# GroupNorm statistics on VectorE: one-column operations rewritten with per-partition scalars, and the division by the pixel count folded into the averaging matrix

**Profile.** How to read it: one execution, slowest core, us unless ns; L and a number is a source line. 1 busy time by engine, 2 the same in 40 slices (tenths; PEclk the granted TensorE clock), 3 DMA queues, 4 the chain that set the end, 5 groups by cost and what they waited for, 6 DMA issues and landing times.

```text
span 2252.0 us, 33586 instructions
## 1 busy us (share of the span) xinstructions
PE 2152.1 (96%) x10404; PEld 1078.3 (48%) x10404; DVE 1896.9 (84%) x2578; ACT 1191.4 (53%) x1893; POOL 1609.4 (71%) x770
## 2 busy tenths in 40 slices
PE   5779999999999999999999999999999999999999
PEld 2335454544545454554545445454554545455544
DVE  7998898988889898888999888988888989888621
ACT  6665464654636455463645546465564646545320
POOL 4667787877878777787877778787787878778600
PEclk9999999999999999999999999999999999999999
DMA  4100202011020200101020020202002020000010
GB/s 165 57 1 17 82 26 82 25 53 56 25 83 26 82 27 24 76 33 76 26 82 26 25 84 26 82 25 82 27 25 83 26 82 25 25 26 25 28 39 33
DMA packets 36915, 108.15 MB, mean 48 GB/s; under 512 B 2944, under 2 KB 32224, under 8 KB 32736
## 3 DMA queue, kind: packets, MB, share of 16 engines
q1 hardware_dynamic: 36704, 105.62, 12.3%
HBM read 54.23 MB, written 51.38 MB: 47 GB/s over the span
## 4 chain that ended last, share of the span: by engine, by line
PE 80%; DVE 11%; POOL 4%; issue 3%; DMA 0%; SPq 0%; ACT 0%; DVEq 0%; POOLq 0%; ACTq 0%
PE PS L781 61%; PE PS L756 7%; PE PS L734 6%; PE PS L745 5%; DVE PROD L579 4%; POOL X L337 3%; DVE TMP L530 1%; DVE WZ L598 1%; DVE MSQ L519 1%; DVE PS L579 1%; POOL X L294 1%; DVE X L579 0%; DVE HL L605 0%; DVE X L613 0%; DMA X<-identity_dram 0%
## 5 line engine op out<-in xcount | busy, mean ns | idle before, releaser
L781 PE MATMUL PS<-HL,CW 128*128 128x440 f16 (+2 forms) x8064 | 1727.0, 357 | 2.9 <-DVE X L585 2.9
L337 POOL TENSOR_TENSOR X<-X,PROD 128x896 f32<-128x896 f32 x618 | 1292.1, 2091 | 212.2 <-DVE PROD L585 120.3
L781 PEld LDWEIGHTS PS<-HL,CW 128*128 128x128 f16 x8064 | 781.9, 97 | 811.6 <-issue 45.8
L579 DVE TENSOR_TENSOR PROD<-PS,XN 128x896 f32<-128x896 f32 x784 | 849.6, 1085 | 167.9 <-PE PS L756 143.2
L407 ACT ACTIVATE WH<-PS,B,MASK 96x448 f16<-96x448 f32 x336 | 241.5, 719 | 619.2 <-PE PS L745 618.9
L350 ACT ACTIVATE JUNK_X<-X 128x784 f16<-128x784 f32 (+1 forms) x464 | 411.0, 889 | 10.7 <-POOL X L337 10.7
L337 POOL TENSOR_TENSOR X<-PROD 128x896 f32<-128x896 f32 x103 | 220.0, 2136 | 231.8 <-DVE PROD L579 231.8
L756 PE MATMUL PS<-WZ,SEL 96*128 96x448 f16 x1008 | 359.2, 356 | 7.7 <-DVE PROD L579 2.9
L745 PE MATMUL PS<-T,W 128*96 128x448 f16 x672 | 187.3, 361 | 66.1 <-DVE WZ L598 63.7
L598 DVE SCALAR_TENSOR_TENSOR WZ<-PS,B,WH 96x448 f16<-96x448 f32 x336 | 225.8, 672 | 7.9 <-ACT WH L407 7.9
L613 DVE SCALAR_TENSOR_TENSOR X<-PS,CSC,X 128x448 f32<-128x448 f32 x224 | 150.9, 674 | 96.3 <-PE PS L781 96.3
(11 more groups left out here) (64 smaller groups left out, 769.4 us busy)
## 6 DMA issues: line engine op xcount, KB each, us to landing
out_dram<-X SPq DMA_DIRECT2D x112, 448.0 KB, 2.9
X<-x_dram SPq DMA_DIRECT2D x30, 1568.0 KB, 9.8
X<-x_dram SPq DMA_DIRECT2D x4, 784.0 KB, 6.6
X<-conv_w_dram SPq DMA_DIRECT2D x1, 2304.0 KB, 11.6
W2F<-w2t_dram SPq DMA_DIRECT2D x1, 144.0 KB, 7.5
W<-w1t_dram SPq DMA_DIRECT2D x1, 128.0 KB, 7.9
SEL<-sel_dram SPq DMA_DIRECT2D x1, 72.0 KB, 6.9
GAVG<-group_avg_dram SPq DMA_DIRECT2D x1, 64.0 KB, 8.2
```

The lines of the kernel that those rows point to most:

```text
L337: pool.tensor_tensor(acc, PROD[:, 0, :, :] if k == 1 else acc, PROD[:, k % RING, :, :], ALU.add).then_inc(added, 2 if k == 1 else 1)
L579: ins = dve.tensor_tensor(dst, both, shifted, ALU.mult)
L781: ins = pe.matmul(grid(PS[:, CONV + o, 0:BLK])[:, r0:r1, c0:c1], CW[:, h, t, k, P * o:P * (o + 1)], HL[:, h, ROWS * b + di + r0:ROWS * b + ...
```

**Old kernel.**

| | before |
|---|---|
| time, median of 3 (range) | 2254.61 us (2254.4 to 2254.64) |
| the profiled execution's own time | 2253.83 us |
| its span in the trace | 2252.0 us |
| PE busy | 2152.1 us (96%) |
| DVE busy | 1896.9 us (84%) |
| POOL busy | 1609.4 us (71%) |
| ACT busy | 1191.4 us (53%) |
| PE idle before the matmuls of L745 in the whole span | 66.1 us, of it 63.7 us until DVE's L598 had ended |
| chain that ended last, by engine | PE 80%, DVE 11%, POOL 4%, issue 3% |
| chain that ended last, DVE's L530 and L519 | 1% each |
| granted TensorE clock | 0.989 of full speed |

**Task.**

```python
def _gn(v, G=32, eps=1e-5):                      # v: 16 x 256 x 56 x 56, float32
    g = v.reshape(B_, G, C_ // G, H_, W_)
    m = jnp.mean(g, axis=(2, 3, 4), keepdims=True)
    s = jnp.var(g, axis=(2, 3, 4), keepdims=True)
    return ((g - m) / jnp.sqrt(s + eps)).reshape(v.shape)

# layer 0: per-pixel weights from two 1x1 convolutions, applied to the 3x3 patches
t = relu(bn(einsum('bchw,oc->bohw', gn, w1)))
weight = einsum('bchw,oc->bohw', t, w2) + b2     # 16 groups x 9 taps
x = x + (weight * patches(gn)).sum(taps)
# layer 1: 3x3 convolution 256 -> 256 with weights sign(w) * mean(|w|)
x = x + conv3x3(_gn(x), sign_weights)
```

**Patch.** The step TOT x 1/(KT*PIX) into AGG is gone: the averaging matrix holds 1/(4*KT*PIX) in place of 1/4, and the matmul reads TOT. Five operations with two tensor operands of one column become tensor_scalar operations with one tensor operand, the other operand being read as a per-partition scalar. The counts of the semaphore chain stay as they were.

```diff
@@ channel_stats
-                link(dve.tensor_reduce(TOT[:, kind, :], PART[:, kind, :, 0:pieces], mybir.AxisListType.X, ALU.add),
-                     kind, n * STEPS + 1)
-                dve.tensor_scalar(AGG[:, kind, :], TOT[:, kind, :], 1.0 / (KT * PIX), None, ALU.mult
-                                  ).then_inc(chain[kind], 1)
+                dve.tensor_reduce(TOT[:, kind, :], PART[:, kind, :, 0:pieces], mybir.AxisListType.X, ALU.add
+                                  ).then_inc(chain[kind], 2)
@@ group_variance
-                link(dve.tensor_tensor(MSQ[:, one], GRP[:, kind, 0:1], GRP[:, kind, 0:1], ALU.mult), kind, s + 4)
-                link(dve.tensor_tensor(DIF[:, one], GRP[:, kind, 1:2], MSQ[:, one], ALU.subtract), kind, s + 5)
+                link(dve.tensor_scalar(MSQ[:, one], GRP[:, kind, 0:1], GRP[:, kind, 0:1], None, ALU.mult), kind, s + 4)
+                link(dve.tensor_scalar(DIF[:, one], GRP[:, kind, 1:2], MSQ[:, one], None, ALU.subtract), kind, s + 5)
@@ scale_and_bias
-                link(dve.scalar_tensor_tensor(out=TMP[:, one], in0=RS0[:, one], scalar=RS0[:, one], in1=VAR[:, one],
-                                              op0=ALU.mult, op1=ALU.mult), kind, s + 8)
+                link(dve.tensor_scalar(TMP[:, one], RS0[:, one], RS0[:, one], VAR[:, one], ALU.mult, ALU.mult), kind, s + 8)
                 link(dve.tensor_scalar(MSQ[:, one], TMP[:, one], -0.5, 1.5, ALU.mult, ALU.add), kind, s + 9)
-                link(dve.tensor_tensor(scale, RS0[:, one], MSQ[:, one], ALU.mult), kind, s + 10)
-                link(dve.scalar_tensor_tensor(out=bias, in0=GRP[:, kind, 0:1], scalar=-1.0, in1=scale,
-                                              op0=ALU.mult, op1=ALU.mult), kind, s + 11)
+                link(dve.tensor_scalar(scale, RS0[:, one], MSQ[:, one], None, ALU.mult), kind, s + 10)
+                link(dve.tensor_scalar(bias, GRP[:, kind, 0:1], scale, -1.0, ALU.mult, ALU.mult), kind, s + 11)
                 if kind == 0:
-                    dve.scalar_tensor_tensor(out=BACK[:, parity, 0:1], in0=VAR[:, one], scalar=1.0 / XSCALE, in1=scale,
-                                             op0=ALU.mult, op1=ALU.mult)
+                    dve.tensor_scalar(BACK[:, parity, 0:1], VAR[:, one], scale, 1.0 / XSCALE, ALU.mult, ALU.mult)
@@ group_average
-                pe.matmul(PS[:, HID, STAT], GAVG[:, :], AGG[:, kind, :], start=True, stop=True).then_inc(group_sum[kind], 1)
+                pe.matmul(PS[:, HID, STAT], GAVG[:, :], TOT[:, kind, :], start=True, stop=True).then_inc(group_sum[kind], 1)
@@ host
-        "group_avg_dram": np.kron(np.eye(P // 4), np.full((4, 4), 1 / 4)).astype(np.float32),
+        "group_avg_dram": np.kron(np.eye(P // 4), np.full((4, 4), 1 / (4 * KT * PIX))).astype(np.float32),
```

More of the change, by code:

```diff
@@ L125, in program @@
         TOT = sb("TOT", [P, 2, 2])
-        AGG = sb("AGG", [P, 2, 2])
         GRP = sb("GRP", [P, 2, 2])
```

**After the run.** Faster: a run takes 2.9% less time than it did.

| | before | after |
|---|---|---|
| time, median | 2254.51 us (4 runs, 2253.58 to 2254.64) | 2189.0 us (4 runs, 2188.15 to 2189.74) |
| ratio after / before | | 0.971, 95% interval 0.9693 to 0.9727 |
| span of the profiled execution | 2252.0 us | 2186.9 us |
| DVE busy | 1896.9 us | 1811.8 us |
| PE busy | 2152.1 us | 2131.0 us |

The kernel is 65.5 us faster, 2.9%. The span falls by 65.1 us: 44.0 us of it is idle time of PE, and 21.1 us is busy time of PE, although PE runs the same 10404 matmuls on the same data.

The account below looks back on a forecast made before the run. PE, 96% busy, was taken to bound the kernel; regaining 31 to 35 us of idle time in 14 images and some 3 us in the first was summed to about 35 us less, 2219 us, range 2209 to 2241.

Parts of the forecast that it names:

- That PE bounds the kernel and waits once an image for DVE's weight rows: PE 96% busy; its one steady idle stretch, before the weight-tile matmuls, 35.3 us in 14 images, 2.5 us an image.
- That the three operations wait out GpSimd's additions, two SBUF tensors or two columns being the condition: Kind 0 chain: operations of 1441, 1208 and 903 ns wait for a DVE-POOL port; one-column, one-tensor forms about 0.16 us.
- The case that one-column forms with a per-partition scalar wait as well: One-column forms waiting as before win only the AGG part, about 2243 us; POOL slipping additions between them gives about 2265 us.
- That NORM_UP, the two-column step at the end of the chain, would inherit part of the product's wait: Chain end: NORM_UP reached during POOL's addition, ending about 1162.1 us instead of 1162.85; product brings 0.75 us, not 1.9.
- That PE gains only its idle time: PE takes back only idle time: 2.2 to 2.5 us in 14 images, 31 to 35 us; first image some 3 us.
- The idle term: PE idle time regained: 31 to 35 us over 14 images, and some 3 us in the first image.
- priced it at some 12 us: Removing the AGG step: about 1.2 us a chain; if only this part is won, about 2243 us.

**Why the prediction was wrong.**

**The main cause of the gain.** Three tiny VectorE operations in the chain of each input image's statistics stood waiting for GpSimd's additions. They made TensorE idle for 2.5 us an image, and after 8 of the 13 such stops in steady state the granted clock fell to 0.50. The change takes all three waits away. Trace against trace, 44.0 of the 65.1 us are TensorE idle time. The clock's loss, (1 - granted clock) x length, fell by 17.2 us (24.0 to 6.8), of which 15.1 us lie where TensorE was busy. The rest, 3.9 or 6.0 us of busy time, is not explained and lies within the scatter of the traces. A kernel in which nothing waited for GpSimd in the new operations, but VectorE was held up once an image by 3.38 us of unrelated work, took 2251.8 us: lateness of VectorE alone is enough to bring back both the idle time and the lower clock, and with them nearly the old time.

**That PE bounds the kernel and waits once an image for DVE's weight rows: right, but for the count.** 35.3 us of such idle time in steady state became 0.0. It lay in 13 images, not the 14 of the prediction: 2.5 us in one long stop and 0.2 us in a short one that the prediction did not see.

**That the three operations wait out GpSimd's additions, two SBUF tensors or two columns being the condition: right.** With one column and one tensor operand the product took 273 ns in place of 1441 and the squared mean 214 in place of 903. With two columns, still with one tensor operand and the same scalars, they took 1512 and 1123 ns and ended within 0.02 us of the addition. "SBUF — State Buffer" in the Trainium skill, section "Who interferes with whom", says that a VectorE instruction with two SBUF inputs contends with a GpSimd instruction that reads SBUF, and that one in a two-port mode, which `tensor_scalar` can enter, contends with GpSimd as well, for a shared pair of ports. The traces agree in both forms: 1441 ns for the product with two tensors, 1512 ns for it with two columns. The case that one-column forms with a per-partition scalar wait as well did not come true: the trace has them run in 0.21 to 0.28 us in the midst of an addition. "Vector Engine (DVE) Microarchitecture Reference" in the Trainium skill, section 5.1, would let an odd count with equal source and destination enter the two-port mode; one column, which may be read as such a case, did not wait here, and the measurement decides.

**That NORM_UP, the two-column step at the end of the chain, would inherit part of the product's wait: right in kind, far too large.** I put it at over 1 us in the chain shown. In that place of the new trace it ended with the addition, but only some 0.09 us late. The product began 0.60 us into the addition, not with it as before, and the reciprocal ahead of it had waited 0.48 us for the square root. From the product's start to NORM_UP went 1.25 us, where I had reckoned 0.92. Its mean rose from 163 to 250 ns, 2.8 us in all.

**That PE gains only its idle time: this step failed.** The sum was 31 to 35 us for 14 steady images and 3 us for the first. It read the PE row as a fixed amount of work plus idle time. But busy time depends on the granted clock, and the page of before had it at 0.989: 1.1% of 2252 us is about 25 us of lost clock, which the prediction did not use. 17.2 us of it came back, 15.1 by busy time alone. The 13.8 us in steady state are the sure part: delaying VectorE by 3.38 us once an image in the changed kernel brought such a loss back (22.4 us, 13 falls), and a delay of 1.92 us, which made stops of at most 0.9 us, brought no fall there. So longer stops cost idle time plus clock, and curing them gives back both. That the 3.4 us less of loss in the first 300 us shortened the time is not shown.

**The idle term itself was too small.** The forecast was about 33 us in steady state and 3 in the first image. Measured: 36.9 us in steady state (37.4 to 0.5): the whole 35.3 us before the weight-tile matmuls went, nothing of a stop was left, and idle time beside them went too; and 7.1 us in the first 300 us (58.4 to 51.3). Of these a stop of 6.83 us that became 4.32 us is 2.5, one of 3.90 us that became 2.25 is 1.7, and two of 2.24 and 0.30 us, of the same kind as in steady state, went whole. The clock's loss there fell by another 3.4 us.

**The sum again, from what was measured:** 36.9 + 7.1 for idle time, 13.8 + 3.4 for the clock and 3.9 unexplained make 65.1 us. My range reached down to 2209 us and had no case for the clock. With the 17.2 us known only now, the middle would have been near 2202 us, and idle time that I had too small would still have been missing.

**Parts do not add.** Taking away the AGG step (the scaling by 1/(KT*PIX)) from the old kernel gave 24 us, where the prediction had priced it at some 12 us, 2243 us for it alone. Putting it back into the changed kernel cost 10; putting the two-tensor product back alone cost 8. VectorE's rows end 0.7 us ahead of need in the changed kernel, so a single wait is mostly absorbed. With two of the waits in the kernel, the squared mean's and the product's on two columns, the time was 2247.85 us, 59 us more.

**What to carry to other kernels.**

When TensorE shows short stops and its mean granted clock is below 1, count the clock's loss, (1 - granted clock) x span, as part of what removing the stops may give back. Here about 25 us stood there, and 15 to 17 came back beside 44 us of idle time. A tiny VectorE operation whose mean is several times that of its equals should be set beside GpSimd's instructions on the timeline: if both end together, write it with one SBUF tensor, one column and per-partition scalars, or fold it into a matrix. Price such a wait by how late it makes the next consumer, not by its own length: 48 us of it cost 10 us where there was slack.

**What the runs showed that I had not expected.**

- Stops of 1.85 to 2.53 us were followed by the lower level of the granted clock, and eight matmuls took 2.73 to 2.97 us for 1.72, though PE had been busy throughout for over 12 us before the stop. Not every such stop did it, and the longest did not do it most often. With 13 long stops in steady state each, there were 8 falls in the kernel before (stops of 2.5 us), 6 without the AGG step (1.9 us), 12 with two columns (2.0 us) and 13 with the delay of 3.38 us (2.35 us). Stops of up to 0.9 us brought none in steady state. What decides within the longer ones is open.
- A one-column `tensor_scalar` with one SBUF scalar took 0.21 us and with two scalars 0.27, against 0.15 to 0.16 for immediates or for `tensor_tensor` when nothing was in the way. The rewritten forms are slower in themselves and win only by not waiting. Three of those rewritten (the difference, the scale and the bias) did not wait in the old chain shown either: they took 0.16 us there, after the additions. In the new one they run during additions, so their old two-tensor forms might well have begun to wait; no run shows it.
- Taking VectorE's work away can lengthen another wait: without AGG the squared mean's mean rose from 903 to 1070 ns, since it then met POOL's additions at another point.
